# Earlier routing counts in a mixture-of-experts block, and the last expert's down products ahead of the last shared block

**Trace summary.** One profiled execution on the slowest core, in us unless ns is written; L12 is line 12 of the kernel. 1 busy time (PEld: TensorE's weight loads), 2 busy tenths in 40 slices (PEclk: granted clock), 3 DMA queues, 4 the chain that ended last, 5 costly groups with the idle time before them and its releaser, 6 DMA issues. The chain is left out here.

```text
span 1170.1 us, 10302 instructions
## 1 busy us (share of the span) xinstructions
PE 1058.6 (90%) x3644; PEld 612.5 (52%) x3644; DVE 467.1 (40%) x944; ACT 286.7 (25%) x567; POOL 235.3 (20%) x266
## 2 busy tenths in 40 slices
PE   6799899999979999999989999997987349898998
PEld 3444444444456677777634444443333238774775
DVE  5585765355121111111033432203677826663000
ACT  2215233430001111111111112114753512443000
POOL 2112111002710000000027456422364410000000
PEclk9799999999989999999999999999999569999999
DMA  9600000211576666676243102000042364232440
GB/s 356 272 1 0 1 1 1 91 62 45 201 223 204 221 200 206 218 225 207 63 153 108 56 16 73 0 1 10 0 180 108 144 225 144 90 108 73 135 152 18
DMA packets 52851, 134.38 MB, mean 115 GB/s; under 512 B 5392, under 2 KB 21904, under 8 KB 49984
## 3 DMA queue, kind: packets, MB, share of 16 engines
q1 hardware_dynamic: 42640, 106.91, 27.5%
q0 software_dynamic: 5664, 18.35, 4.6%
q10 hardware_dynamic: 4496, 8.46, 1.9%
HBM read 95.69 MB, written 38.28 MB: 114 GB/s over the span
## 5 line engine op out<-in xcount | busy, mean ns | idle before, releaser
L1092 PE MATMUL ps<-arena 128*128 128x256 f32 (+1 forms) x768 | 171.0, 383 | 8.2 <-DVE arena L1162 8.2
L1092 PEld LDWEIGHTS ps<-arena 128*128 128x128 f32 (+1 forms) x768 | 140.8, 183 | 42.2 <-issue 15.8
L2087 PE MATMUL ps<-arena,xnt 128*128 128x256 f32 x448 | 101.7, 384 | 4.0 <-DVE arena L2244 2.8
L1174 DVE TENSOR_TENSOR arena<-ps,arena 128x256 f32<-128x256 f32 (+1 forms) x48 | 20.3, 423 | 204.2 <-ACT arena L1133 204.2
L2087 PEld LDWEIGHTS ps<-arena,xnt 128*128 128x128 f32 x448 | 85.6, 192 | 20.0 <-issue 5.8
L1211 POOL DMA_INDIRECT arena<-expert_out,small x32 | 34.1, 1066 | 279.9 <-DMA expert_out<-arena 270.9
L1107 PE MATMUL ps<-arena 128*128 128x512 f32 (+1 forms) x192 | 85.1, 592 | 0.0
L779 PE MATMUL ps<-xnt,arena 128*128 128x512 f32 (+1 forms) x192 | 83.5, 593 | 0.0
L1685 PE MATMUL ps<-arena 128*128 128x512 f32 x128 | 64.0, 644 | 13.1 <-DVE rows L1729 9.8
L461 PE MATMUL ps<-arena,xnt 128*128 128x512 f32 x128 | 58.3, 600 | 2.1 <-DVE arena L660 2.0
L1133 ACT ACTIVATE arena<-ps 128x256 f32<-128x256 f32 (+1 forms) x48 | 18.4, 383 | 169.0 <-PE ps L1092 169.0
(11 more groups left out here) (311 smaller groups left out, 1448.4 us busy)
## 6 DMA issues: line engine op xcount, KB each, us to landing
xnt<-in_chunks_dram SPq DMA_DIRECT2D x48, 512.0 KB, 3.5
arena<-in_w_expert_dram SPq DMA_DIRECT2D x16, 1408.0 KB, 6.1
arena<-in_w_expert_dram SPq DMA_DIRECT2D x16, 768.0 KB, 5.3
rows_kept<-rows SPq DMA_DIRECT2D x4, 2050.0 KB, 6.8
expert_in<-arena SPq DMA_DIRECT2D x1, 8192.0 KB, 33.9
arena<-expert_in SPq DMA_DIRECT2D x64, 128.0 KB, 6.6
expert_out<-arena ACTq DMA_DIRECT2D x16, 512.0 KB, 6.6
out_dram<-arena SPq DMA_DIRECT2D x16, 256.0 KB, 2.0
```

Of the source, the lines that this page charges most:

```text
L1092: mm = pe.matmul(ps[0:FROWS[m], up_bank[p][m], h * CAP:(h + 1) * CAP], w[:, j, lo:lo + FROWS[m]], k.xet[p][:, j, :], start=(j == 0), stop= ...
L2087: mm = pe.matmul(bank((what, i))[:, hh * SEL:(hh + 1) * SEL], chunk(what, i)[:, j, hh * P:(hh + 1) * P], ht[:, j, :], start=(j == 0), stop ...
```

**Old kernel.**

| | before |
|---|---|
| median of 3 runs | 1171.5 us (1168.76 to 1175.6) |
| the profiled execution: its time, span | 1171.88 us, 1170.1 us |
| TensorE busy | 1058.6 us (90%) |
| VectorE, ScalarE, GpSimd busy | 467.1, 286.7, 235.3 us |
| TensorE busy in 225 to 267, 267 to 326, 334 to 580 us | 41.72 of 42, 58.65 of 59, 246.00 of 246 us |
| granted clock in 326 to 334, 334 to 341, 341 to 348 us | 0.70, 0.61, 1.00 of full speed |
| granted clock in 616 to 622, 622 to 630 us | 1.00, 0.79 |
| one addition of the shared expert on VectorE (L823) | 0.69 us |
| TensorE's wait in the last shared block (L791, for VectorE) | 3.01 us |
| group L1092, expert up products | 768, 171.0 us busy |

**Reference program.**

```python
scores = jnp.sqrt(jax.nn.softplus(xt @ gate_w.T))
_, idx = jax.lax.top_k(scores + gate_b, K)               # K = 2 of E = 16
w = jnp.take_along_axis(scores, idx, axis=1); w = w / jnp.sum(w, axis=1, keepdims=True)
e = idx.reshape(-1)
onehot = jax.nn.one_hot(e, E, dtype=jnp.int32)
pos = jnp.sum(onehot * (jnp.cumsum(onehot, axis=0) - 1), axis=1)
valid = pos < CAP                                        # CAP = 256
buf = jnp.zeros((E, CAP, D), xt.dtype).at[e, posc].add(x_pairs)
g = jnp.einsum('ecd,eid->eci', buf, W1); u = jnp.einsum('ecd,eid->eci', buf, W3)   # I = 352
out = jnp.einsum('eci,edi->ecd', jax.nn.silu(g) * u, W2)
y_pairs = out[e, posc] * (w.reshape(-1) * valid)[:, None]
y = y_pairs.reshape(T, K, D).sum(axis=1)
shared = (jax.nn.silu(xt @ Ws1.T) * (xt @ Ws3.T)) @ Ws2.T
x = x + y + shared                                       # then a layer norm and linear attention
```

**Change tried.** The order of work changes in three places, and no operation is added or taken away. VectorE makes both choices and their sum before it adds the first shared block's results. TensorE does the count product between the gate and the up products of the second block's first slice (it was ahead of that block's third slice), and VectorE takes the hidden products of slices 1 and 2 behind the positions. At the end of the experts, the last down products come ahead of all of the last shared block, and VectorE combines only behind all three of its hidden products.

```diff
-def shared_up(k, pe, inner, n, m):
+def shared_up(k, pe, inner, n, m, parts="gu"):
     up, _ = weights(k.w_shared)
-    for h, what in enumerate("gu"):
+    for what in parts:
+        h = "gu".index(what)
         inner.free(pe, (what, n, m))
...
                 for m_ in range(FM):
-                    if (n, m_) == (1, 2):
-
+                    if (n, m_) == (1, 0):
+                        shared_up(k, pe, inner, n, m_, "g")
                         pe.wait_ge(s["chosen"], 1)
                         outer.free(pe, ("before",))
                         b = ps[:, outer.bank(("before",)), :]
                         pe.matmul(b[:, 0:E_], c(k, "before"), m, start=True, stop=True)
                         pe.matmul(b[:, E_:2 * E_], c(k, "ones"), m, start=True, stop=True).then_inc(outer.filled, 1)
+                        shared_up(k, pe, inner, n, m_, "u")
+                        continue
                     shared_up(k, pe, inner, n, m_)
...
             choose(0, first)
+            choose(1, second)
+            dve.tensor_tensor(m, first, second, ALU.add).then_inc(s["chosen"], 1)
             for i in range(BT):
                 add_shared(0, i)
-            hidden(1, 0)
-            choose(1, second)
-            dve.tensor_tensor(m, first, second, ALU.add).then_inc(s["chosen"], 1)
...
-            hidden(1, 1)
             outer.full(dve, ("before",))
...
             give(0, first)
+            hidden(1, 0)
+            give(1, second)
+            hidden(1, 1)
             hidden(1, 2)
-            give(1, second)
             for i in range(BT):
                 add_shared(1, i)
...
-            shared_up(k, pe, inner, last_block, 0)
             down(NE - 1)
-            for m in range(1, FM):
+            for m in range(FM):
                 shared_up(k, pe, inner, last_block, m)
...
             for m in range(FM):
                 shared_hidden(k, dve, inner, last_block, m, shared, m)
-                if m:
-                    for i in range(2 * (m - 1), 2 * m):
-                        combine(k, dve, i)
+            for i in range(BT):
+                combine(k, dve, i)
             normalise(k, dve, 0)
```

**Forecast.** TensorE was taken to bound both places touched. From 1171.5 us, 4.4 gained at the gap and 0.7 lost at the last expert gave 1167.8 us, with possible clock effects of 1 us either way left out; range 1163.8 to 1171.5.

**After the run.** Run time stayed within half a per cent, down by 0.38%.

The changed kernel takes 1167.14 us (median of 16 runs, 1165.07 to 1173.65) against 1172.23 us for the kernel before in the same sessions (16 runs, 1168.76 to 1178.76). The ratio is 0.9962, with a 95% interval of 0.9947 to 0.9976: 0.38% or about 4.5 us faster. The profiled execution took 1167.02 us, its span 1165.2 us.

The account below looks back on a forecast made before the run.

Parts of the forecast that it names:

- The routing term: Idle gap of TensorE between shared expert and first routed expert: earlier scatters let experts start at 329.5, not 333.88, gaining 4.4 us.
- The clock behind that gap: First 96 expert products, slowed by a low clock after the gap: the shorter gap may return 1 us.
- The last expert's term: End of the experts: VectorE combines only after all three hidden products, starting at 606.5 instead of 604.96; 0.7 us lost.
- The clock behind the longer wait at the end: Behind the last expert: the longer idle gap of TensorE may lower the clock and take as much as 1 us.
- The way to slower: Loads of rows land no earlier because the barrier sets them; 6 us idle at the end costs 2 to 3 us: 1175.

**Why the prediction was right.**

**The main cause.** The kernel became 4.5 us faster because TensorE's idle time between the shared expert and the first routed expert fell from 8.22 to 3.69 us. With only the routing part of the change the kernel took 0.9954 of the time before (0.9937 to 0.9972), with the same 3.69 us; with only the end of the experts changed it took 1.0034 (1.0021 to 1.0047), with 8.17 us of idle time still there.

**The routing term, right in size and in reason.** Forecast were 4.4 us: the scatters come 10.2 us earlier, but the gap can shrink only to the last shared addition, plus 1.65 us of barrier, plus 1.44 us to the first product, 3.8 us in all. Measured were 10.25 us of lead, a gap of 3.69 us and so 4.53 us gained. That the rows no longer set the gap was shown by doing the count product (TensorE's product ahead of the scatters) eight products later: the scatters came 3.4 us later and the gap stayed at 3.69 us. That the rest of it is the barrier is read from the trace, where VectorE waits 1.57 us for the barrier between the last shared addition and the turning of the experts' rows; no run took the barrier away.

**The clock behind that gap, right.** Forecast was about 1 us back; the first 96 expert products took 22.64 instead of 23.69 us. The granted clock in the seven microseconds from the first of them on was 0.61 before (334 to 341 us) and 0.76 after (the row has the stretch, its length, busy us by engine, the granted clock, DMA share, GB/s):

```profile
328.00:335.00 7.00, 7.00 (x26) 5.86 (x26) 1.20 (x2) 0.38 (x1) 0.00 (x0) 0.76 0.93 394
```

**The last expert's term, right in sign and about right in size.** Forecast were 0.7 us lost, since the additions of gathered rows moved behind the third hidden product of the shared expert (VectorE's product of the gate and the up results), and TensorE's 3.01 us stall was only to move to the next barrier. 0.80 us were lost against the kernel before, in the changed kernel and again with this half alone, and the wait at that barrier grew from 2.31 to 6.40 us. Against the kernel with the routing alone, whose products ran at a lower clock there, it is 0.40 us, and in the whole times this term cannot be seen (1166.43 us without it, 1167.14 with it). The forecast gave the earlier gathers no worth; they have some, and the order of VectorE spent it. With only that order put back (two tiles of tokens combined behind the second hidden product, two behind the third) the kernel took 1160.40 us, a ratio of 0.9899 to the kernel before (0.9881 to 0.9918), with 1.65 us of waiting at the barrier instead of 6.40.

**The clock behind the longer wait at the end, not as feared.** The forecast let it take 1 us. The sixteen transpositions behind that wait took 3.48 us instead of 2.61, but the 32 products behind them 13.90 instead of 14.95, 0.14 us gained in all up to the next products. The kernel before had a slow stretch there too (0.79 granted from 622 to 630 us, behind a wait of only 2.31 us), so there was little left to lose.

**The way to slower did not come.** It was that the barrier and not the scatters set when the first rows arrive, so that nothing is gained at the gap, and that 6 us of idle time behind the last expert cost 2 to 3 us of clock. The rows were loaded 10 us earlier, and the barrier bounds the gap only since then; the 6.40 us of idle time did come, and cost no more than before.

The sum of 1167.8 us met 1167.14 us, and part of that closeness is luck. The sum counted from 1171.5 us, and the kernel before took 1172.23 in the sessions of the result. A gain of 3.7 us was forecast; the ratio gives 4.5, and the touched parts of the two traces add up to 4.92, mostly because the second clock term did not come. In the traces 1.55 us gained ahead of these parts and 1.57 us given back behind them, in code that did not change, cancel.

**What to carry to other kernels.**

A lead on a chain is worth what lies between it and the next thing that gates the same point: 10.25 us of earlier scatters bought 4.53 us, because a barrier behind other work came next. When transfers are made to come earlier, the engine that uses them must also be told to use them earlier: the gathers came in time, but VectorE's first addition of gathered rows stood behind a product for which it sat idle 6.17 us. Putting the additions of two tiles ahead of that product took the kernel from 1167.14 to 1160.40 us, more than the change itself had gained.

**What the runs showed of the hardware.**

A wait of one length gave two clocks. In the last layer TensorE waits 2.76 us for VectorE ahead of the same sixteen products; they took 3.71 us in the kernel before (granted clock 1.00 in the ten microseconds around) and 6.75 us in the kernel with only the end of the experts changed (0.66), almost twice as long and so for the most part at the lower of the two levels, 1.2 GHz. In the seven microseconds of work ahead of that wait the granted clock was 1.00 in both. It happened again at the end of the shared expert: the same 20 down products took 8.86 us behind a stall of 3.01 us (kernel before, granted clock 1.00) and 10.56 us behind one of 2.81 us (routing alone, 0.84).

The first of these is 3.0 us, as much as the sum of the two halves misses: -0.46% and +0.34% make -0.12%, the whole change gave -0.38%, and 0.26% of 1171 us is 3.0 us. The intervals of the three ratios taken together leave about 0.26% either way, so this agreement proves little by itself. A gain of a few microseconds can be covered or doubled by the clock in a stage that nobody touched: the slowest of the 25 runs of the kernel before took 1176.05 us at a granted clock of 0.953 over the whole run, the fastest 1166.89 at 0.961.

The Trainium skill, in "TensorE: Matmul & The Clock Gate" (Part 1: The HAM clock gate), gives the array 1.2 GHz when it has been idle and 2.4 GHz when it has been busy, and says that the number of slow products at a kernel's start differs between runs of one kernel. The 6.75 and 3.71 us agree with it in direction, but deep in the kernel, and for two kernels that differ elsewhere. For two executions of one kernel no trace here counts the slow products; what the runs show is the clock of the whole run, 0.953 to 0.961 in the kernel before.
